# The second edge pass of a four-layer graph network without the additions on GpSimd between its gathers

## The diff under test

`softmax_pass`, which builds the first and the second pass, takes an argument `pauses`. Where it is false there is no tile `pause` and no semaphore `paused`, and `fetch` gets None for both, as the third pass has always called it: the memset and the 1568 additions on GpSimd are left out. The second pass sets it to false; the first keeps the additions, and so does the fourth, which another function builds. `fetch` itself, the slots, the waits and the programs of all other engines are the same.

```diff
-def softmax_pass(nc, name, c, dram, res, table, idx, width, dot, acc, q, hist=None, spare=None):
+def softmax_pass(nc, name, c, dram, res, table, idx, width, dot, acc, q, hist=None, spare=None, pauses=True):
...
-        pause, paused = p.sb("pause", [P, PAUSE]), p.sem("paused")
+        pause, paused = (p.sb("pause", [P, PAUSE])[:], p.sem("paused")) if pauses else (None, None)
...
-                fetch(nc, pool, res, rows, table, width, idx_r, idx_in, rows_in, rows_ready, wv_done, slot_free, pause[:], paused)
+                fetch(nc, pool, res, rows, table, width, idx_r, idx_in, rows_in, rows_ready, wv_done, slot_free, pause, paused)
...
         softmax_pass(nc, "edges1", c, dram, res, dram["gat"], dram["idx_src"], 132, False, sums[:, 0:NT * 132],
-                     a_dst[:], hist=out_deg[:], spare=q2[:, 0:WIDE * GE].bitcast(BF16))
+                     a_dst[:], hist=out_deg[:], spare=q2[:, 0:WIDE * GE].bitcast(BF16), pauses=False)
```

## What the kernel has to compute

```python
def _L1_gnn_ref(x, edge_index, ln1_g, ln1_b, W, att_src, att_dst, ...):
    ...
    src = jnp.concatenate([edge_index[0], loops])
    dst = jnp.concatenate([edge_index[1], loops])
    ...
    xh = (h @ W).reshape(n, H, C)
    a_src = jnp.einsum('nhc,hc->nh', xh, att_src)
    a_dst = jnp.einsum('nhc,hc->nh', xh, att_dst)
    alpha = jax.nn.leaky_relu(a_src[src] + a_dst[dst], NEG_SLOPE)
    amax = jax.ops.segment_max(alpha, dst, num_segments=n)
    alpha = jnp.exp(alpha - amax[dst])
    denom = jax.ops.segment_sum(alpha, dst, num_segments=n)
    alpha = alpha / denom[dst]
    msg = xh[src] * alpha[:, :, None]
    out = jax.ops.segment_sum(msg, dst, num_segments=n)
```

## Where the time went without the edit

| | us |
|---|---|
| median of 2 timed runs | 10247.02 (10246.74 to 10247.3) |
| span of the profiled execution | 10249.9 |
| TensorE busy | 6727.6 (66%) |
| VectorE (DVE) busy | 5252.7 (51%) |
| ScalarE (ACT) busy | 2540.2 (25%) |
| GpSimd (POOL) busy | 7842.2 (77%) |

### Its profile

One profiled execution on the slowest core, in us unless ns is written; L12 is line 12 of the kernel. 1 busy time (PEld: TensorE's weight loads), 2 busy tenths in 40 slices (PEclk: granted clock), 3 DMA queues, 4 the chain that ended last, 5 costly groups with the idle time before them and its releaser, 6 DMA issues. The chain is left out here.

```text
span 10249.9 us, 166763 instructions
## 1 busy us (share of the span) xinstructions
PE 6727.6 (66%) x38290; PEld 5398.6 (53%) x38291; DVE 5252.7 (51%) x13802; ACT 2540.2 (25%) x6808; POOL 7842.2 (77%) x11114
## 2 busy tenths in 40 slices
PE   4967777777775676676675444444447777777777
PEld 3756666656644555555554333333334555555554
DVE  4256666666675666666666221222214555555555
ACT  1323333333334444444444100000002111111111
POOL 0178888888856888888886577777773888888884
PEclk9966666676675555555555555555555767676667
DMA  3333333333322222222221222222222333333332
GB/s 111 149 89 88 88 87 87 87 87 87 87 64 49 46 47 47 47 47 47 47 47 39 54 53 53 53 53 53 53 51 66 91 91 90 92 91 91 91 91 64
DMA packets 379653, 731.27 MB, mean 71 GB/s; under 512 B 169770, under 2 KB 219233, under 8 KB 373126
## 3 DMA queue, kind: packets, MB, share of 16 engines
q0 software_dynamic: 251264, 621.88, 23.2%
q1 hardware_dynamic: 100762, 97.56, 2.9%
q10 hardware_dynamic: 27500, 10.39, 0.4%
HBM read 652.50 MB, written 76.88 MB: 71 GB/s over the span
## 5 line engine op out<-in xcount | busy, mean ns | idle before, releaser
L465 POOL DMA_INDIRECT edges_rows<-conv_rows,edges_idx_r x1568 | 1494.4, 953 | 543.5 <-issue 469.0
L465 POOL DMA_INDIRECT edges_rows<-kv_typed,edges_idx_r x1568 | 1628.5, 1039 | 268.6 <-issue 264.4
L465 POOL DMA_INDIRECT edges_rows<-gat_rows,edges_idx_r x1568 | 1567.9, 1000 | 266.3 <-issue 260.4
L465 POOL DMA_INDIRECT edges_rows<-kv_rows,edges_idx_r x1568 | 1521.1, 970 | 272.2 <-issue 267.8
L629 PE MATMUL edges_ps_sum<-edges_wv,edges_pick 128*128 128x132 f32 x7040 | 1692.3, 414 | 6.3 <-DVE sums L829 6.3
L1025 PE MATMUL edges_ps_sum<-edges_rows,edges_pick 128*128 x3520 | 877.0, 431 | 1123.6 <-POOLq L475 1062.3
L629 PEld LDWEIGHTS edges_ps_sum<-edges_wv,edges_pick 128*128 128x128 f32 x7040 | 1449.6, 302 | 242.4 <-issue 237.5
L472 POOL TENSOR_TENSOR edges_pause<-edges_pause 128x56 f32<-128x56 f32 x4704 | 1465.5, 312 | 107.2 <-issue 18.2
L1025 PEld LDWEIGHTS edges_ps_sum<-edges_rows,edges_pick 128*128 128x128 f32 x3520 | 765.5, 322 | 1234.9 <-issue 1234.9
L1123 PE MATMUL edges_ps_q<-q,edges_pick_t 128*128 x3520 | 731.8, 373 | 641.6 <-DVE edges_prod L1186 641.6
L1123 PEld LDWEIGHTS edges_ps_q<-q,edges_pick_t 128*128 128x128 f32 x3520 | 632.3, 269 | 740.4 <-issue 740.3
(11 more groups left out here) (345 smaller groups left out, 10808.9 us busy)
## 6 DMA issues: line engine op xcount, KB each, us to landing
kv_typed<-l0pre_out SPq DMA_DIRECT2D x49, 1024.0 KB
edges_rows<-kv_typed,edges_idx_r POOLq DMA_INDIRECT x1568, 2.8
edges_rows<-gat_rows,edges_idx_r POOLq DMA_INDIRECT x1568, 2.6
edges_rows<-conv_rows,edges_idx_r POOLq DMA_INDIRECT x1568, 2.5
edges_rows<-kv_rows,edges_idx_r POOLq DMA_INDIRECT x1568, 2.8
edges_feat_r<-visit_features ACTq DMA_DIRECT2D x660, 10.0 KB
kv_rows<-l3pre_kv SPq DMA_DIRECT2D x7, 896.0 KB
edges_flag_r<-visit_flags ACTq DMA_DIRECT2D x220, 16.0 KB, 2.3
```

The source lines that it names most:

```text
L465: pool.indirect_dma_start(rows[:, k, g * width:(g + 1) * width], None, table, bass.IndirectOffsetOnAxis(ap=idx_r[:, k, g:g + 1], axis=0)). ...
```

## On the chip

Change in run time: -2.3%.

The changed kernel takes 10010.18 us in the median of two runs (10009.62 to 10010.74), against 10247.02 before: 0.977 of it (95% interval 0.9752 to 0.9788), 237 us less, where 220 were forecast. A later run on another chip gave 0.9764 (0.9748 to 0.9781).

The account below looks back on a forecast made before the run. GpSimd was taken to bound the second edge pass, the vector engine nearly level. Less 150 us of waits and 70 of faster instructions, the pass falls from 2400 to 2180 us: 220 off 10247.0, 10027 us, range 9990 to 10115.

Parts of the forecast that it names:

- What bounds the pass: Second edge pass: GpSimd works without a break, the vector engine nearly level, waiting for it some 150 of 2400 us.
- the fours: Four consecutive second-pass visits, one of each kind; idle times ahead of L814 total 4.22 or 4.89 us, taken as table loads.
- The vector engine's waits: Second pass, idle time ahead of L814: 150 us (103 to 177) of true waiting for rows would go.
- Its instructions: Second pass, vector engine: L823 and L914 get faster without additions, 90 us, of which 70 taken (bounds 0 and 90).
- the 9% case: Second pass: only the wait goes, gathers keep L823 and L914 slow; 150 us off, 10097 us; chance 9%.
- GpSimd's side: Second pass: gathers take over the additions' stalls, 1.330 us each, 2084 us, with 28 us to the end 2112 us.
- The mean distance of gathers: Second pass: gathers about 1.39 us apart in the mean, 1.26 undisturbed, the difference being GpSimd waiting for L814.
- The sum: Second pass: 2400 - 2180 = 220 us off, giving 10027 us, 2.1%, beside the 2% that measurement can tell.
- That the gathers inherit the stalls: Second pass: GpSimd stays the limit near 1.42 us a gather; 147 us off, 10100 us; chance 13%.
- "Slower": Second pass: four vector instructions a visit each held up 0.29 us; 10537 us; slower by over 2% given 0.03.
- "GpSimd alone": Second pass: GpSimd alone sets it, at the third pass's pace; 396 us off, 9851 us; chance 6%.
- the prediction's second case: Second pass: gathers meet the same vector instructions and inherit stalls that additions absorb; 147 us off, 10100 us; chance 13%.

Follow-up runs that it names:

- The fill: The kernel before, with each second-pass addition replaced by a zero fill of a larger tile that reads nothing; 10221.81 us, 0.996 of the kernel before.

## Looking back

### Why the prediction came out as it did

- **What bounds the pass**: right. The label "GpSimd" on the vector engine's idle time was mostly table loads, as the little changed idle times in the fours show. (Of the 34.5 us ahead of the additions that I counted as labelled issue, the row labels 6.9 so; the rest, 0.02 us for each addition, has no label.)
- **The vector engine's waits**, 150 us: its idle time ahead of L814 fell by 132. I had allowed 15 us for shorter L914s that only lengthen idle time, which would account for most of the difference; by itself it was not measured.
- **Its instructions**, 90 us of busy time, 70 on the path: L823 and L914, from which the 90 were worked out, lost 79, and all instructions together 95. The fill shows that the additions slowed L823 and L914. That the gathers might keep it (the 9% case) did not come about.
- **GpSimd's side**, 2084 us of gathers: this step failed. GpSimd's gathers took 2113 us from first to last start, and without the 123 us of waiting for L814 they come to 1990, 1.27 each, or 1.28 if 0.30 us of issue is counted for each of the 72 waits; the third pass has 1.260. I let the gathers inherit the stalls of the additions and keep their own; a gather's mean lies 0.032 us above its median now, against 0.038, the additions' 0.034 is not on top, and the median fell from 0.958 to 0.944. It was hidden, because this side did not set the pass; for the first and fourth passes the same step made my expectations 30 to 60 us too small (in the first they also left out that the vector engine's busy time would fall, from 1605 to 1556 us).
- **The mean distance of gathers** came out at 1.348 us instead of 1.39 for other reasons, since the vector engine sets it now: the pass is 15 us shorter than forecast, GpSimd ends 52 us ahead of it, and my 1.39 is 2180 us divided by 1567, which leaves out even the 28 us that I had counted.
- **The sum**: 220 forecast, 235 found in the pass, 237 by the timed runs. The waits gave 18 us less than forecast, the instructions 25 more, and 8 had not been priced; that the misses nearly cancel is partly the 15 us above and partly luck. It is near enough the 2% line that the forecast could not say clearly on which side it would fall.
- **The rivals.** That the gathers inherit the stalls falls by their undisturbed 1.25 us and GpSimd's waits for L814. "Slower" falls: L823 stays between 0.280 and 0.321 us beside back-to-back gathers. "GpSimd alone" falls by the 509 us of idle time that stay.

### What to carry to other kernels

Before pricing a faster producer, split the consumer's wait: put the idle times of several repeats side by side, and what does not vary with the producer (here about 1 us of table loads ahead of a visit) will stay whatever the label says. Where two engines are nearly level, the gain from one is the slack of the other, plus what they cost each other. Filler between DMA issues deserves a run without it in every place where it stands: here it cost in all three passes.

### What the hardware showed that I had not expected

In the second pass, gathers stall where they meet one vector instruction. Of its 1426 gathers between 3270 and 5200 us in the changed kernel, 149 take over 0.1 us more than the median, and in the timelines all 149 overlap a `lo_hot` comparison of L914, which 533 of the 1426 overlap. In the kernel before it is 125 of 125 (3270 to 5500 us, where 411 of 1476 overlap one), with one addition per group 194 of 194, with the fill 156 of 159. So gathers do go on meeting the vector instructions, as the prediction's second case has it; only they did not stall more than before. A fill that reads nothing left the mean at 0.999 us, as the addition did, so it is not the addition's reading that stalls the gathers. That a filler moves other gathers onto the comparison would fit, but was not tried. In the first pass, where the mean gather took 1.039 us at a median of 0.960 with additions and 0.963 at 0.946 without, I did not trace what the gathers meet.

The reverse happens too. L843, for which the profile names one input, takes 0.41 instead of 0.20 us in 31 of 99 cases in the same stretch of the changed kernel; all 31 end within 0.06 us of the end of a gather, and none of the other 68 do. With one addition per group it is 60 of 100.

And TensorE, which had nothing taken away from it, was granted more clock where the fourth pass became denser: 0.69 before and 0.80 without additions, both means between the two levels (0.50, which is 1.2 GHz, and 1.00, which is 2.4 GHz), at a TensorE busy share of 72 and 73%. The second pass, busy 68% before and 75% without additions, stayed at the lower level throughout. What moved the clock is open. The last fence has the fourth pass of the kernel before, then the second and the fourth of the kernel without additions, with columns as in rows 10.

```profile
7838.00:10160.00 2322.00, 1662.97 (x7494) 1333.44 (x7494) 1280.62 (x2647) 325.29 (x883) 1989.27 (x3136) 0.69 0.32 90
```
```profile
2820.00:5000.00 2180.00, 1630.63 (x12981) 1344.12 (x12981) 1367.40 (x4534) 968.93 (x2644) 1530.73 (x1569) 0.50 0.23 52
...
7270.00:9290.00 2020.00, 1480.89 (x7543) 1177.36 (x7544) 1313.11 (x2679) 337.85 (x926) 1483.63 (x1568) 0.80 0.37 105
```
